# Reordering and re-dividing the middle attention stage of a fused cross-attention and expert kernel

**Profiler page.** One profiled execution on the slowest core, in us unless ns is written; L12 is line 12 of the kernel. 1 busy time (PEld: TensorE's weight loads), 2 busy tenths in 40 slices (PEclk: granted clock), 3 DMA queues, 4 the chain that ended last, 5 costly groups with the idle time before them and its releaser, 6 DMA issues.

```text
span 487.1 us, 9530 instructions
## 1 busy us (share of the span) xinstructions
PE 412.6 (85%) x2597; PEld 338.1 (69%) x2597; DVE 366.7 (75%) x1499; ACT 336.8 (69%) x638; POOL 315.1 (65%) x241
## 2 busy tenths in 40 slices
PE   3999899489999449798688999888999889998876
PEld 2787678168998438787366767766777777677765
DVE  3799987113333238887899999999999999999981
ACT  3466352244445035665679999999999999999995
POOL 5126666505555500000389999999999999999993
PEclk9999995769999855755979999999999999999998
DMA  6996112116776160000000000000000000000000
GB/s 196 342 267 199 50 45 89 45 44 197 200 201 184 43 173 1 12 1 2 11 11 12 11 22 22 22 11 11 22 22 22 11 16 16 22 22 16 17 8 16
DMA packets 46515, 32.02 MB, mean 66 GB/s; under 512 B 4155, under 2 KB 42651, under 8 KB 46491
## 3 DMA queue, kind: packets, MB, share of 16 engines
q1 hardware_dynamic: 42635, 25.01, 18.5%
q0 software_dynamic: 2624, 6.43, 3.7%
q10 hardware_dynamic: 1232, 0.31, 0.3%
HBM read 19.02 MB, written 10.62 MB: 61 GB/s over the span
## 4 chain that ended last, share of the span: by engine, by line
POOL 36%; PE 24%; issue 14%; DVE 14%; ACT 8%; DMA 3%; POOLq 1%; ACTq 0%; DVEq 0%; SPq 0%
POOL arena_sb L497 20%; POOL arena_sb L489 12%; PE banks L985 6%; PE banks L995 6%; DVE picked_sb L1547 5%; POOL slot_rows L446 3%; ACT sc_sb L694 3%; DVE xh_sb L1472 1%; ACT arena_sb L763 1%; PE banks L1040 1%; PE banks L892 1%; ACT xn_sb L533 1%; DMA bv_sb<-bv 1%; PE banks L1049 1%; PE banks L978 1%
## 5 line engine op out<-in xcount | busy, mean ns | idle before, releaser
L497 POOL TENSOR_TENSOR arena_sb<-arena_sb,picked_sb 128x1096 f32<-128x1096 f32 (+1 forms) x46 | 151.8, 3329 | 10.1 <-DVE picked_sb L1547 10.1
L489 POOL TENSOR_TENSOR arena_sb<-near_sb,sim_y_sb 128x1024 f32<-128x1024 f32 (+1 forms) x32 | 74.1, 2338 | 69.7 <-DVE near_sb L1512 69.7
L1547 DVE SCALAR_TENSOR_TENSOR picked_sb<-arena_sb,best_sb,banks 128x548 f32<-128x548 f32 x128 | 90.3, 777 | 0.2 <-POOL arena_sb L489 0.2
L763 ACT ACTIVATE arena_sb<-arena_sb,bsum_sb 128x548 f32<-128x548 f32 x124 | 83.0, 742 | 8.3 <-DVE bsum_sb L1555 7.4
L1129 PEld LDWEIGHTS banks<-ident_sb,arena_sb 128*128 128x128 f32 x496 | 57.8, 153 | 24.7 <-issue 16.2
L1129 PE MATMUL banks<-ident_sb,arena_sb 128*128 128x128 f32 x496 | 61.8, 279 | 5.0 <-DVE arena_sb L1560 5.0
L755 ACT ACTIVATE arena_sb<-arena_sb 128x2192 f32<-128x2192 f32 x32 | 65.6, 2051 | 0.2
L483 POOL DMA_INDIRECT token_rows<-arena_sb,token_of_sb x32 | 30.7, 960 | 37.0 <-DVE arena_sb L1399 28.6
L1094 PEld LDWEIGHTS banks<-xt_sb,w_up_t_sb 128*128 128x128 f32 x256 | 32.8, 200 | 19.5 <-ACT w_t_sb L529 17.5
L1119 PE MATMUL banks<-w_down_t_sb,h_sb 128*128 128x128 f32 x256 | 35.8, 285 | 8.9 <-DVE x_all_sb L1566 8.9
L1094 PE MATMUL banks<-xt_sb,w_up_t_sb 128*128 128x128 f32 x256 | 36.9, 290 | 6.6 <-ACT w_t_sb L529 5.9
(11 more groups left out here) (180 smaller groups left out, 838.0 us busy)
## 6 DMA issues: line engine op xcount, KB each, us to landing
w_sb<-w SPq DMA_DIRECT2D x32, 256.0 KB, 3.5
slot_rows<-arena_sb POOLq DMA_DIRECT2D x4, 528.0 KB, 6.1
arena_sb<-slot_rows SPq DMA_DIRECT2D x16, 132.0 KB, 2.2
x_all_sb<-x SPq DMA_DIRECT2D x8, 256.0 KB, 3.3
token_rows<-x_all_sb SPq DMA_DIRECT2D x8, 256.0 KB, 2.7
x_all_sb<-token_rows SPq DMA_DIRECT2D x8, 256.0 KB, 4.8
xt_sb<-x_t_sb SPq DMA_DIRECT2D x32, 64.0 KB, 1.9
out<-x_all_sb SPq DMA_DIRECT2D x32, 64.0 KB, 1.5
```

The source lines that it names most:

```text
L489: pool.tensor_tensor(vv[p][:, 0:n, 0:DENSE].rearrange("p h (i j) -> p h i j", i=XI), near[p][:, 0:n, TOP:2 * TOP].unsqueeze(3).broadcast_t ...
L497: pool.tensor_tensor(pp[p][:, heads, :], pp[p][:, heads, :], picked[p][:, heads, :], ALU.mult).then_inc(weighed, 1)
L763: ins = act.activation(pp[p][:, h, :], pp[p][:, h, :], ACT.Silu, scale=bsum[p][:, h:h + 1])
L1547: ins = dve.scalar_tensor_tensor(out=picked[p][:, h, :], in0=vv[p][:, h, 0:WIDE], scalar=best[p][:, h, TOP - 1:TOP], in1=scores_of(p), op0 ...
```

**Old kernel.**

| | us |
|---|---|
| median of 3 runs | 486.14 |
| lowest and highest run | 486.07 and 488.97 |
| the profiled execution, device time | 488.88 |
| span of the profiled execution | 487.1 |
| mean granted TensorE clock in it | 0.905 of full |
| busy, PE / PEld / DVE / ACT / POOL | 412.6 / 338.1 / 366.7 / 336.8 / 315.1 |

**Reference program.**

```python
x = x + _L0_xattn_ref(_layernorm(x), ctx_1024, ..., 16)   # sparse cross attention, 16 heads
x = x + _L0_ffn_ref(_layernorm(x), ...)                   # 16 experts, capacity 256
x = x + _L1_xattn_ref(_layernorm(x), ctx_1024, ctx_1024)  # the middle stage
x = x + _L1_ffn_ref(_layernorm(x), ...)                   # product keys, 512 experts, dense part

def _L1_xattn_ref(query, key, value):
    scores = jnp.einsum('bqd,bkd->bqk', query, key) * d ** (-0.5)
    scores = jnp.where(tril, scores, -jnp.inf)
    return jnp.einsum('bqk,bkd->bqd', jax.nn.softmax(scores, axis=-1), value)
```

**Patch.** The change rewrites the middle stage only, and adds one constant.

- The causal mask becomes bf16, and POOL makes a bf16 copy of the identity at the start. `scores` gets one more matmul, identity times mask (bf16, 308 columns), which adds the mask in PSUM. DVE's mask addition goes; `maximum` and `exps` read PSUM.
- `exps` no longer writes sums; DVE `shares` makes them by a reduction over `sc` (128x308) ahead of the reciprocal.
- `last_tokens` of groups 0 to 6 moves from DVE to POOL; that of group 7 stays on DVE.
- TensorE's order becomes: tokens_t(0), tokens_t(1), scores(0), scores(1), tokens_t(2), and in each turn probabilities_t(g), scores(g+2), attention(g), last_tokens_t(g-2), tokens_t(g+3). `last_tokens_t` now writes bank 4p, and last_tokens_t(6) comes behind the loop. ACT's and DVE's orders are rearranged to fit.

```diff
-        causal = sb("causal", [P, TK])
+        causal = sb("causal", [P, TK], BF16)
+        ident_bf = sb("ident_bf", [P, P], BF16)
+            step(pool.tensor_copy(ident_bf[:, :], ident[:, :]))
+            def last_tokens(g):                      # POOL, the same four operations as on DVE
+                p = g % 2
+                pool.wait_ge(croot3_ready, g + 1)
+                if g >= 2:
+                    pool.wait_ge(xt3_mm, g - 1)
+                for t in range(BT):
+                    ins = pool.tensor_scalar(xh[p][:, t, :], x_all[:, g * BT + t, 0:D], cmv3[p][:, t, 0:1], crstd[p][:, t:t + 1],
+                                             ALU.subtract, ALU.mult)
+                ins.then_inc(cxh_ready, 1)
+            for g in range(NB - 1):
+                last_tokens(g)
 # ScalarE
-                    act.wait_ge(x3_ready, g - 1)
-                for t in range(BT):
-                    ins = act.activation(sc[p][:, t, :], sc[p][:, t, :], ACT.Exp, bias=cbias[p][:, t:t + 1],
-                                         scale=cscale[p][:, t:t + 1], accum_out=csum[p][:, t:t + 1])
+                    act.wait_ge(cpt_mm, g - 1)
+                    act.wait_ge(csum_ready, g - 1)
+                for t in range(BT):
+                    ins = act.activation(sc[p][:, t, :], bank[4 * p + 1][:, t * TK:(t + 1) * TK], ACT.Exp, bias=cbias[p][:, t:t + 1],
+                                         scale=cscale[p][:, t:t + 1])
+            for g in range(NB):
+                exps(g)
+                if g >= 3:
+                    last_tokens_out(g - 3)
+                if g + 2 < NB:
+                    tokens_out(g + 2)
+                if g + 2 < NB:
+                    roots2(g + 2)
+                probabilities_out(g)
+                if g:
+                    roots3(g - 1)
 # TensorE
-                    pe.wait_ge(cmax_ready, g - 1)
-                for t in range(BT):
-                    ins = pe.matmul(bank[4 * p + 1][:, t * TK:(t + 1) * TK], xn_t[p][:, t, :], ctx_t[:, g * BT + t, :],
-                                    start=True, stop=True)
-                ins.then_inc(csc_mm, 1)
+                    pe.wait_ge(cexp_ready, g - 1)
+                for t in range(BT):
+                    pe.matmul(bank[4 * p + 1][:, t * TK:(t + 1) * TK], xn_t[p][:, t, :], ctx_t[:, g * BT + t, :],
+                              start=t == 0, stop=False)
+                pe.matmul(bank[4 * p + 1][:, 0:BT * TK].rearrange("p (b k) -> p b k", b=BT), ident_bf[:, :],
+                          causal[:, :].unsqueeze(1).broadcast_to([P, BT, TK]), start=False, stop=True).then_inc(csc_mm, 1)
+            for g in range(NB):
+                probabilities_t(g)
                 if g + 2 < NB:
                     scores(g + 2)
-            attention(NB - 1)
+                attention(g)
+                if g >= 2:
+                    last_tokens_t(g - 2)
+                if g + 3 < NB:
+                    tokens_t(g + 3)
             last_tokens_t(NB - 2)
 # VectorE
-                step(dve.tensor_tensor(sc[p][:, :, :], bank[4 * p + 1][:, 0:BT * TK].rearrange("p (b k) -> p b k", b=BT),
-                                       causal[:, :].unsqueeze(1).broadcast_to([P, BT, TK]), ALU.add))
-                dve.tensor_reduce(cmax[p][:, :], sc[p][:, :, :], AXX, ALU.max, negate=True).then_inc(cmax_ready, 1)
+                dve.tensor_reduce(cmax[p][:, :], bank[4 * p + 1][:, 0:BT * TK].rearrange("p (b k) -> p b k", b=BT), AXX, ALU.max,
+                                  negate=True).then_inc(cmax_ready, 1)
+                dve.tensor_reduce(csum[p][:, :], sc[p][:, :, :], AXX, ALU.add).then_inc(csum_ready, 1)
+                dve.wait_ge(csum_ready, g + 1)
                 step(dve.reciprocal(csum[p][:, :], csum[p][:, :]))
+            for g in range(NB):
+                if g:
+                    add_attention(g - 1)
+                    statistics3(g - 1)
+                shares(g)
+                if g + 3 < NB:
+                    statistics2(g + 3)
+                if g + 2 < NB:
+                    maximum(g + 2)
+                    biases(g + 2)
             add_attention(NB - 1)
             statistics3(NB - 1)
             last_tokens(NB - 1)
```

More of the change, by code:

```diff
@@ L222, in program @@
         x2_in = [sem(f"x2_in{n}") for n in range(NB)]
-        cc_mm, cc_ready = sem("cc_mm"), sem("cc_ready")
+        cc_mm, cc_ready, csum_ready = sem("cc_mm"), sem("cc_ready"), sem("csum_ready")
         (cstat2_ready, crstd2_ready, cstat3_ready, cxnt_mm, cxnt_ready, csc_mm, cmax_ready, cbias_ready, cexp_ready, cpt_mm,
@@ L706, in last_tokens_out @@
                 copy(xt3_ready, x3_t[:, g * BT:g * BT + BT, :],
-                     bank[4 * (g % 2) + 3][:, :].rearrange("p (b t) -> p b t", b=BT))
+                     bank[4 * (g % 2)][:, :].rearrange("p (b t) -> p b t", b=BT))
             tokens_out(0)
             roots2(0)
-            exps(0)
             tokens_out(1)
-            probabilities_out(0)
             roots2(1)
[L715 to L726, removed]
+            for g in range(NB):
[9 more added lines that the diff above has]
+                    roots3(g - 1)
+            last_tokens_out(NB - 3)
             last_tokens_out(NB - 2)
@@ L1019, in tokens_t @@
                     pe.wait_ge(cxnt_ready, g - 1)
+                if g >= 6:
+                    pe.wait_ge(xt3_ready, g - 5)
                 for t in range(BT):
@@ L1046, in attention @@
                 if g >= 2:
-                    pe.wait_ge(xt3_ready, g - 1)
+                    pe.wait_ge(x3_ready, g - 1)
                 for t in range(BT):
@@ L1054, in last_tokens_t @@
                 p = g % 2
-                pe.wait_ge(x3_ready, g + 1)
                 pe.wait_ge(cxh_ready, g + 1)
+                if g + 2 < NB:
+                    pe.wait_ge(cxnt_ready, g + 3)
+                if g >= 2:
+                    pe.wait_ge(xt3_ready, g - 1)
                 for t in range(BT):
-                    ins = pe.transpose(bank[4 * p + 3][:, t * P:(t + 1) * P], xh[p][:, t, :], ident[:, :])
+                    ins = pe.transpose(bank[4 * p][:, t * P:(t + 1) * P], xh[p][:, t, :], ident[:, :])
                 ins.then_inc(xt3_mm, 1)
             tokens_t(0)
+            tokens_t(1)
             scores(0)
-            tokens_t(1)
-            probabilities_t(0)
             scores(1)
[L1066 to L1072, removed]
+            tokens_t(2)
+            for g in range(NB):
+                probabilities_t(g)
                 if g + 2 < NB:
                     scores(g + 2)
-            attention(NB - 1)
+                attention(g)
+                if g >= 2:
+                    last_tokens_t(g - 2)
+                if g + 3 < NB:
+                    tokens_t(g + 3)
             last_tokens_t(NB - 2)
@@ L1162, in turn @@
                         keys(i + 2, 1)
-            pe.wait_ge(cmax_ready, NB)
+            pe.wait_ge(cexp_ready, NB)
             keys(FIRST, 0)
@@ L1440, in maximum @@
                 if g >= 2:
-                    dve.wait_ge(cpt_mm, g - 1)
-                step(dve.tensor_tensor(sc[p][:, :, :], bank[4 * p + 1][:, 0:BT * TK].rearrange("p (b k) -> p b k", b=BT),
-                                       causal[:, :].unsqueeze(1).broadcast_to([P, BT, TK]), ALU.add))
-                dve.tensor_reduce(cmax[p][:, :], sc[p][:, :, :], AXX, ALU.max, negate=True).then_inc(cmax_ready, 1)
+                    dve.wait_ge(cbias_ready, g - 1)
+                dve.tensor_reduce(cmax[p][:, :], bank[4 * p + 1][:, 0:BT * TK].rearrange("p (b k) -> p b k", b=BT), AXX, ALU.max,
+                                  negate=True).then_inc(cmax_ready, 1)
             def biases(g):
@@ L1449, in biases @@
                 dve.wait_ge(cmax_ready, g + 1)
+                if g >= 2:
+                    dve.wait_ge(cexp_ready, g - 1)
                 dve.tensor_tensor(cbias[p][:, :], cmax[p][:, :], cscale[p][:, :], ALU.mult).then_inc(cbias_ready, 1)
@@ L1477, in _ @@
             statistics2(0)
+            statistics2(1)
             maximum(0)
             biases(0)
-            statistics2(1)
-            shares(0)
             maximum(1)
             biases(1)
[L1484 to L1495, removed]
+            statistics2(2)
+            for g in range(NB):
[5 more added lines that the diff above has]
+                    statistics2(g + 3)
+                if g + 2 < NB:
+                    maximum(g + 2)
+                    biases(g + 2)
             add_attention(NB - 1)
```

**Outcome.** The edit saved 1.7% of the run time.

| | before | changed |
|---|---|---|
| median, us | 486.11 (485.8 to 488.97, 4 runs) | 478.47 (478.11 to 479.01, 4 runs) |
| ratio of the runs, 95% interval | | 0.983 (0.9808 to 0.9853) |
| profiled execution: device time / span | 488.88 / 487.1 | 478.64 / 476.9 |
| first statistics of the middle stage, to the first near_tops of the last | 173.89 to 234.80: 60.9 | 174.01 to 225.99: 52.0 |
| from there to the span's end | 252.3 | 250.9 |

The forecast was 480.0. By medians the change gains 7.6 us (the ratio's interval is 7.1 to 9.3 us), between the two profiled executions 10.2; of those, 8.9 lie in the middle stage and 1.4 behind it. Cut at VectorE's additions of attention (`add_attention`), the stage divides so: up to the first of them 11.6 us before and 10.9 after; the seven turns from the first to the last 44.3 and 32.8; from the last to near_tops 5.0 and 8.2.

The account below looks back on a forecast made before the run. It took TensorE at half clock and VectorE at full clock to bound the middle stage. From the profiled 488.88 us it took off 8.9 (3.7 at half clock, the rest from a clock rise): 480.0, range 476.0 to 485.3.

Parts of the forecast that it names:

- VectorE's turn: Middle stage: without last tokens and mask, with the sums' reduction, about 5.1 us; the bound at full clock, hidden at half.
- TensorE's terms: Middle stage's half-clock turn: remaining work 5.86, copy wait 0.21, mask product 0.35, together 6.42 us against 6.57.
- The mask product: New bf16 weight load and 308 columns in each TensorE turn of the middle stage, put at 0.35 us.
- The wait for the copy: TensorE's scores wait for the copy of the token transposes, 0.21 us a turn at half clock.
- larger than 0.2: Sign that the prediction is wrong: a new TensorE wait on ACT's copies above 0.2 us.
- The wait for the exponentials: TensorE's 0.71 us idle per half-clock turn of the middle stage, to vanish with scores made two turns ahead.
- If the clock rises by turn 4 and stays: Full clock from middle-stage turn 4 through the tail gives 5.3 us on top of 3.7, 9.0 us.
- the middle of the cases: Among cases with a clock rise (about 6, 9.0 or 11.6 us), 8.9 us taken; chance 0.60.
- rival (a): Clock stays half through the middle stage, only 3.7 us gained, 485.2 us; chance 0.18.
- GpSimd: Four tensor_scalar a middle-stage turn at 0.56 us each, 2.24, under TensorE's turn; shows only once, at the end.
- The rival of the shared port: VectorE's bias waits out GpSimd instructions, up to 0.56 us in about five turns, 482.8 us; chance 0.12 together with dear GpSimd.
- (c): Last stage's head starts at half clock, its 7.10 us of PE work becoming 14.2, 492.3 us; chance 0.06.

Follow-up runs that it names:

- The three experiments on VectorE's work: Changed kernel with, one at a time, third normalising back on VectorE, mask back on VectorE, sums back on ScalarE: 480.12, 480.69 and 475.59 us.
- x4_after_fill: Changed kernel plus eight extra bf16 matmuls ahead of each TensorE wait for the exponentials and of the stage's last waits: 475.31 us, ratio 0.9756.
- The second trace of before: The kernel before, unchanged, profiled a second time: 486.70 us.
- y1_before_fill: Kernel before plus eight extra bf16 matmuls ahead of each middle-stage wait for the exponentials: 487.26 us against 487.0, ratio 1.0009.
- y2_order_only: Changed kernel with mask and third normalising back on VectorE, sums back on ScalarE; only orders and banks stay changed: 484.54 us, ratio 0.9941.

**Why the prediction was right, point by point.**

**The bound, and its move.** The prediction named TensorE at half clock and VectorE at full clock. Right for TensorE's cost, but it took the turn to be 6.42 where the clock is half. What the trace shows is 5.12 at both: TensorE's half-clock turn of 6.22 came behind turns in which it had waited up to 1.93 us, so that a single slow turn fell into its slack. Over several half-clock turns on end 6.22 would be expected to show against 5.12; no run has them with this kernel's work. The three experiments on VectorE's work (6.14, 5.64, 4.60) confirm that engine as the bound.

**VectorE's turn.** Predicted 5.1, measured 5.12. This term carried the sum. The reduction was put at 0.58 with its handover; taken out it gives 0.52.

**TensorE's terms.** The half-clock turn was put at 5.86 + 0.21 + 0.35 = 6.42 and measured 6.22. The mask product was too dear: from scores to attention start there are 1.58 + 0.21 = 1.79 us where 1.71 stood, so the mask adds 0.1 and not 0.35. The wait for the copy was 0.25, predicted 0.21; at full clock it was 0.29 to 0.54, so the sign "larger than 0.2" came, but where TensorE has time to spare. The wait for the exponentials was gone behind the turn at half clock; at full clock it is there, 1.3 to 1.9 us (0.15 right after that turn), since VectorE sets the pace. Before, a group's scores stood not one place ahead of its probabilities but three: attention and two sets of transposes lay between the earlier trace rows; the new order puts a whole turn more between them.

**The clock.** It rose at about 181.0 us, with the first probabilities and far ahead of turn 4, fell at 194.7, rose at 201.5, and was at half again from 211.7 to 225.4, past the last stage's first keys products. Both falls came behind stretches in which TensorE waited for VectorE's chain (busy 0.30 us from 192.6 to 194.6, and 0.66 from 209.0 to 211.0). "If the clock rises by turn 4 and stays" was thus wrong in its second half: the earlier rise gave more than was counted, the half-clock end took back what `x4_after_fill` gives when the end is at full clock, 1.4 + 1.3 us. Near_tops came 8.8 us earlier, predicted 8.9 in the middle of the cases. Attention(7) started at 215.6, 12.1 us earlier than before, but from there to near_tops it took 10.4 us instead of 7.2, a path that the prediction carried over as it was. The size is right in part by luck, because these two errors cancel. The evidence that it gave for rival (a), 23 of 25 us at half clock with PE at 95%, fits no stretch: 207.6 to 232.6 has 24 of 25 us at half clock with PE at 89%, and the 95% are those of 188.0 to 200.7.

**GpSimd.** Predicted 0.56 us an operation, measured 0.79, 3.12 for four instead of 2.24. This is the term furthest off in us; the only row at hand, with one constant, was too cheap for this form with two per-partition scalars (which of their differences costs the time was not tried). It is hidden under the turn, as predicted, and shows once at the end, where last_tokens_t(6) waited 1.42 us. The Trainium skill (GPSIMD Engine Reference, 4.1 Engine selection) has one-input elementwise work on GpSimd at roughly line rate; this trace does not bear that out for this form: 793 ns for one, against four of them in 1.11 us on VectorE (at 224.96).

**The rival of the shared port.** The bias, the one VectorE instruction with two SBUF inputs, took 183 ns on average in the changed kernel, and the five of the eight that fell beside GpSimd's work 0.16 to 0.24 us. In the kernel before, with GpSimd idle, its group reads:

```profile
L1450 DVE TENSOR_TENSOR cbias_sb<-cmax_sb,cscale_sb 128x4 f32<-128x4 f32 x8 | 1.3, 163 | 0.8
```

20 ns more on average and 80 at most (0.24 us at 189.98), where up to 560 were feared. By the rule of the Trainium skill (SBUF — State Buffer, "Who interferes with whom") the shared ports are an exclusive lock, and the order of issue decides who is blocked; these rows do not show such a stall for an instruction of four columns, and no run here tried a larger one.

**The other rivals.** (c) came about in part. The head of the last stage was reached at half clock, and its first keys products, which stand in the chain to near_tops, took 3.43 us there; the clock was back at 225.4. Its price was far from 7.1 us: in `x4_after_fill`, at full clock, the way from the last add_attention to near_tops is 1.3 us shorter. (a) did not: the clock did not stay half throughout.

**The 2.7 us between profile and median.** The prediction shifted nothing for it and guessed at clock luck in this stage. The second trace of before refutes the guess, and 1.4 us of the 10.2 between the profiled executions are of that kind: where the stretch from 12 to 6 us before the end ran at clock 0.72 to 0.73 (the first trace of before and the runs y1_before_fill and y2_order_only) the part behind near_tops took 252.3 to 252.7 us, and 250.8 to 251.4 in all nine other traces. The clock of that stretch is not the whole cause: in `x4_after_fill` it was 0.63 and the part took 251.4. Compared instruction by instruction, the first trace of before loses 1.5 us to the second between 477.7 and 481 us, inside its half-clock spell there; in the second trace the spell comes 3.9 us earlier, counted from the end, and costs nothing that lasts. So the medians' 7.6 us are the fairer size of the change.

**What to carry to other kernels.**

Relieve the engine that sets the turn when the clock is full, and weigh each move of work by where it goes: two moves off VectorE gained here, the third, onto it, cost 3 us and hid in the sum. TensorE's slack absorbed a short spell at half clock here, so price the clock only where that engine is waited for, in this kernel in the fill and at the end of the stage. Read the handover between stages as its own chain: three moves there gave 3.9 us of stage, against 8.9 of the whole rewrite.

**What the runs showed of the hardware.**

- Eight bf16 matmuls of 128 columns ahead of each wait went with full clock from 181.3 to 229 us in the changed kernel and for 19 us on end in the one before, whose stage still ended at half clock (0.66 over 226.0 to 233.6); in the kernel before they bought no time.
- GpSimd's tensor_scalar with two per-partition scalars took 793 ns for 128x128 f32, the one with a constant 560.
- A bf16 product of 308 columns behind f32 products held TensorE's order for 0.21 us at half clock and 0.12 at full clock (186.62 to 186.74 us in the changed kernel's weight loads), with 358 ns mean duration.
- Two traces of the kernel before differ in three places by 1 to 2 us each: the start of the middle stage, the stage itself, and the last 10 us.
